# Expert layers: ScalarE takes the first silus and the second weights' high half ahead of the routing weights' copies, and layer 0's bias is filled in later

## The diff under test

In `router`, ScalarE does the two silus of chunk 0 and both parts of chunk 1's high half between the exponential and the copies to `Wb`; `step` leaves them out for chunk 0. In layer 0 the wait for two transfers moves ahead of the high half. VectorE doesn't wait for the copies in layer 0 until after its chunk 0, and its constants follow there. The half identity is made after the twelfth sum over the context instead of the fourth, and TensorE waits for it before it fills in the bias.

```diff
@@ -699,14 +699,6 @@
                         act.activation(dst[:, m, j * HT:(j + 1) * HT], ps[:, 2 * j + m, 0:HT], ACT.Copy)\
                             .then_inc(sem("xnT"), 1)
 
-            def router(r, f):
-                act.wait_ge(sem("r_shift"), ROUTERS.index(r) + 1)
-                act.activation(rp[:, 0:B * f.E], rp[:, 0:B * f.E], ACT.Exp).then_inc(sem("r_exp"), 1)
-                for j in range(2):
-                    act.wait_ge(sem("r_wT"), ROUTERS.index(r) * B + 4 * (j + 1))
-                    act.activation(Wb[:, j * HT:(j + 1) * HT], ps[:, 5 + j, 0:HT], ACT.Copy)\
-                        .then_inc(sem("w_ready"), 1)
-
             def weights_high(f, c, k, part):
 
                 a, z = ((0, f.cols), (f.cols, f.cols + D))[part]
@@ -723,6 +715,23 @@
                     act.wait_ge(sem("xnT"), xnT_count(f.norm))
                     act.activation(xhi[:, m, :], xnT[:, m, :], ACT.Copy).then_inc(sem("xhi"), 1)
 
+            def router(r, f):
+                act.wait_ge(sem("r_shift"), ROUTERS.index(r) + 1)
+                act.activation(rp[:, 0:B * f.E], rp[:, 0:B * f.E], ACT.Exp).then_inc(sem("r_exp"), 1)
+                for hf in range(2):
+                    if f.gated:
+                        act.wait_ge(sem(f.name + "_gu_done"), hf + 1)
+                        act.activation(sg[hf][:, :], ps[:, 2 * hf, 0:HT], ACT.Silu).then_inc(sem("ffn_silu"), 1)
+                if r == "l0":
+                    for n in (2, 3):
+                        act.wait_ge(sem(f"out_a{n}"), 64)
+                for part in range(2):
+                    weights_high(f, (1, 16), 1, part)
+                for j in range(2):
+                    act.wait_ge(sem("r_wT"), ROUTERS.index(r) * B + 4 * (j + 1))
+                    act.activation(Wb[:, j * HT:(j + 1) * HT], ps[:, 5 + j, 0:HT], ACT.Copy)\
+                        .then_inc(sem("w_ready"), 1)
+
             def first_weights(f):
                 for part in range(2):
                     weights_high(f, 0, 0, part)
@@ -740,14 +749,15 @@
                 def step(c, k, loads, unit=None):
 
                     for hf in range(2):
-                        if f.gated:
+                        begun = isinstance(c, int) and c == 0
+                        if f.gated and not begun:
                             act.wait_ge(sem(nm + "_gu_done"), 2 * c + (hf + 1))
                             act.activation(sg[hf][:, :], ps[:, 2 * hf, 0:HT], ACT.Silu).then_inc(sem("ffn_silu"), 1)
                         if hf:
                             high(c, 0)
                         elif not isinstance(c, int) or c:
                             high(c - 1, 1)
-                        if loads is not None:
+                        if loads is not None and not begun:
                             weights_high(f, (c + 1, loads), 1 - k, hf)
                         if unit is not None:
                             u, turn = unit
@@ -798,8 +808,6 @@
                 middle_part(n // 2, n % 2, split_a[n])
 
             router("l0", FFN0)
-            for n in (2, 3):
-                act.wait_ge(sem(f"out_a{n}"), 64)
 
             ffn(FFN0)
 
@@ -912,6 +920,7 @@
 
 
             pe.wait_ge(sem("ones_row"), 1)
+            pe.wait_ge(sem("half_ident"), 1)
             pe.wait_ge(sem("in_l0w"), 112)
             for j in range(4):
                 mm(ps[0:Q, j, :], onesr, brow, True, True)
@@ -940,7 +949,6 @@
                 mm(ps[:, k + 1, 0:D], adn[:, c, :], bdn, True, False)
                 mm(ps[:, k + 1, 0:D], awmat[:, :], mdn[:, c, :], False, True).then_inc(sem("lora"), 1)
 
-            pe.wait_ge(sem("half_ident"), 1)
             pe.wait_ge(sem("in_lora"), 5 * 16)
             pe.wait_ge(sem("in_blk"), 16 * 16)
             for m in range(DM):
@@ -1322,6 +1330,7 @@
                                               accum_out=wkv[:, u % DM, u // DM:u // DM + 1]))
                 if u == 3:
                     link(dve.tensor_reduce(csum, crow, AX.X, ALU.add))
+                if u == 11:
                     dve.wait_ge(sem("in_const"), 16)
                     dve.tensor_scalar(awmat[:, :], ident[:, :], 0.5, None, ALU.mult).then_inc(sem("half_ident"), 1)
                 if u == 4:
@@ -1447,7 +1456,8 @@
                     link(dve.tensor_reduce(w, o.rearrange("q b k e -> q b e k"), AX.X, ALU.add))
                 dve.tensor_copy(wrep.rearrange("q b (e r) -> q b e r", e=E), bc(w.unsqueeze(3), [Q, B, E, f.rep]))\
                     .then_inc(sem("r_wrep"), 1)
-                dve.wait_ge(sem("w_ready"), w_count(r))
+                if r != "l0":
+                    dve.wait_ge(sem("w_ready"), w_count(r))
                 if r == "l3r":
 
                     dve.wait_ge(sem("l3_gate"), 1)
@@ -1456,7 +1466,7 @@
                         add(dve.scalar_tensor_tensor(t, ps[:, 1 + 2 * hf, 0:HT], 0.9, t, ALU.add, ALU.mult))
                     ch.wait()
 
-            def ffn(f):
+            def ffn(f, aside=None):
                 nm = f.name
 
                 def unit(c, hf, weighted):
@@ -1492,6 +1502,8 @@
                 if f is FFN0:
                     for c in range(4):
                         step(c, c >= f.shared, (SPLIT_FIRST + c // 2, c % 2))
+                        if c == 0:
+                            aside()
                     turns = KEPT - SPLIT_FIRST - 2
                     with dve.Fori(0, turns) as i:
                         ch.enter(i, 0, 4)
@@ -1535,20 +1547,23 @@
             lows(6, 7)
             router("l0", FFN0)
 
-            dve.wait_ge(sem("merged"), 2 * FFN1.C)
-            dve.wait_ge(sem("lora_gate"), 1)
-            dve.wait_ge(sem("in_gate"), 80)
-            add(dve.scalar_tensor_tensor(gate[1][:, :, :], ps[:, 7, 300:316].rearrange("p (m e) -> p m e", m=DM), 2.0, gate[1][:, :, :], ALU.mult, ALU.add))
-            dve.wait_ge(sem("in_sim"), 64)
-            add(dve.tensor_scalar(awmat[:, :], ident[:, :], -1.0, 1.0, ALU.mult, ALU.add))
-            ch.wait()
-            link(dve.tensor_tensor(simb[:, :], simb[:, :], awmat[:, :], ALU.mult))
-            link(dve.tensor_tensor(simb[:, :], simb[:, :], ident[:, :], ALU.add))
-
-            dve.wait_ge(sem("aw_sig"), 1)
-            link(dve.memset(awmat[:, :], 0.2 / FFN3.rep))
-            link(dve.tensor_scalar(awmat[:, :], awmat[:, :], awcol[:, :], None, ALU.mult))
-            ffn(FFN0)
+            def constants():
+                dve.wait_ge(sem("w_ready"), w_count("l0"))
+                dve.wait_ge(sem("merged"), 2 * FFN1.C)
+                dve.wait_ge(sem("lora_gate"), 1)
+                dve.wait_ge(sem("in_gate"), 80)
+                add(dve.scalar_tensor_tensor(gate[1][:, :, :], ps[:, 7, 300:316].rearrange("p (m e) -> p m e", m=DM), 2.0, gate[1][:, :, :], ALU.mult, ALU.add))
+                dve.wait_ge(sem("in_sim"), 64)
+                add(dve.tensor_scalar(awmat[:, :], ident[:, :], -1.0, 1.0, ALU.mult, ALU.add))
+                ch.wait()
+                link(dve.tensor_tensor(simb[:, :], simb[:, :], awmat[:, :], ALU.mult))
+                link(dve.tensor_tensor(simb[:, :], simb[:, :], ident[:, :], ALU.add))
+
+                dve.wait_ge(sem("aw_sig"), 1)
+                link(dve.memset(awmat[:, :], 0.2 / FFN3.rep))
+                link(dve.tensor_scalar(awmat[:, :], awmat[:, :], awcol[:, :], None, ALU.mult))
+
+            ffn(FFN0, constants)
 
             def first_queries():
```

## The computation

```python
x = x + L0_xattn(layernorm(x), ctx);  x = x + L0_ffn(layernorm(x))   # 16 experts, top 4, and a shared one
x = x + L1_mha(layernorm(x), ctx);    x = x + L1_ffn(layernorm(x))   # 8 experts, top 2, LoRA
x = x + L2_attn(layernorm(x), ctx);   x = x + L2_ffn(layernorm(x))   # 32 experts, top 8, rerouted
x = x + L3_readout(layernorm(x), ctx); x = x + L3_ffn(layernorm(x))  # 32 slots, top 2, no silu

def _L0_ffn_ref(...):            # x: (800, 256); layers 1 and 2 have the same form
    scores = jax.nn.softmax(x @ gate_weight.T, axis=-1)
    topk_weight, topk_idx = jax.lax.top_k(scores, TOP_K)
    for e in range(N_EXPERTS):
        w_e = jnp.sum(jnp.where(topk_idx == e, topk_weight, 0.0), axis=-1)
        y = y + w_e[:, None] * _glu_ffn(x, gate_up_weights[e], down_weights[e])
    y = y + _glu_ffn(x, shared_gate_up, shared_down)

def _glu_ffn(x, gate_up, down):
    g, u = jnp.split(x @ gate_up.T, 2, axis=-1)
    return jax.nn.silu(g) * u @ down.T
```

## The kernel as it stood

| | |
|---|---|
| time, median of 3 runs | 1204.17 us (1203.23 to 1208.02) |
| time of the profiled execution | 1206.28 us |
| its span | 1204.5 us |
| TensorE busy | 1016.3 us (84%) |
| VectorE busy | 801.9 us (67%) |
| ScalarE busy | 512.1 us (43%) |
| GpSimd busy | 290.4 us (24%) |
| chain that ended last | TensorE 65%, VectorE 19%, issue 7%, GpSimd 3%, ScalarE 3% |

### One profiled run, no edit

One profiled execution on the slowest core, in us unless ns is written; L12 is line 12 of the kernel. 1 busy time (PEld: TensorE's weight loads), 2 busy tenths in 40 slices (PEclk: granted clock), 3 DMA queues, 4 the chain that ended last, 5 costly groups with the idle time before them and its releaser, 6 DMA issues.

```text
span 1204.5 us, 25746 instructions
## 1 busy us (share of the span) xinstructions
PE 1016.3 (84%) x8924; PEld 827.2 (69%) x8924; DVE 801.9 (67%) x1472; ACT 512.1 (43%) x1186; POOL 290.4 (24%) x448
## 2 busy tenths in 40 slices
PE   0597999996988999999978979995389999699967
PEld 0287999994666666766668945664389999556556
DVE  6987888888775788788825544443745555677734
ACT  1154656651665666666643411322044444223312
POOL 1132333430331333223332210002023232101021
PEclk9997999997788999999978989997689999899968
DMA  9654688750486778787411616980011214178301
GB/s 317 192 196 135 201 228 200 192 166 19 90 151 125 144 153 180 154 160 156 94 41 40 198 48 205 320 278 14 0 46 60 65 52 149 63 282 289 136 9 36
DMA packets 54866, 168.15 MB, mean 140 GB/s; under 512 B 10850, under 2 KB 29568, under 8 KB 49696
## 3 DMA queue, kind: packets, MB, share of 16 engines
q1 hardware_dynamic: 54816, 167.50, 50.9%
HBM read 145.77 MB, written 21.71 MB: 139 GB/s over the span
## 4 chain that ended last, share of the span: by engine, by line
PE 65%; DVE 19%; issue 7%; POOL 3%; ACT 3%; DMA 1%; DVEq 0%; SPq 0%; POOLq 0%; ACTq 0%
PE ps L911 62%; DVE sb_mx L1586 7%; POOL sb_wlo L547 3%; PE ps L1220 1%; DVE sb_xnT L1321 1%; DMA sb_arena<-in_ctxP 1%; DVE sb_stat L1268 1%; DVE sb_hlo L1478 1%; ACT sb_sg L745 1%; DVE sb_sg L1466 1%; DVE sb_x L1519 1%; PE ps L956 1%; ACT sb_xnT L699 0%; POOL sb_rstd L535 0%; DVE sb_xn L1282 0%
## 5 line engine op out<-in xcount | busy, mean ns | idle before, releaser
L1586 DVE TENSOR_REDUCE sb_mx<-ps 100x1 f32<-100x482 f32 x384 | 224.6, 651 | 66.7 <-PE ps L911 63.7
L547 POOL TENSOR_TENSOR sb_wlo<-sb_wraw,sb_whi 128x512 fp32r<-128x512 f32 (+1 forms) x122 | 135.6, 1113 | 333.2 <-DVE sb_hlo L1478 182.6
L911 PE MATMUL ps<-sb_arena 128*100 128x256 f32 (+10 forms) x660 | 188.1, 433 | 6.2 <-DVE sb_arena L1634 3.7
L911 PE MATMUL ps<-sb_xhi,sb_whi 128*128 128x400 f32 x472 | 171.0, 362 | 18.4 <-POOL sb_wlo L547 13.3
L911 PE MATMUL ps<-sb_xlo,sb_whi 128*128 128x400 f32 x472 | 167.7, 355 | 0.0
L911 PE MATMUL ps<-sb_xhi,sb_wlo 128*128 128x400 f32 x472 | 166.8, 353 | 0.0
L911 PEld LDWEIGHTS ps<-sb_arena 128*100 128x100 f32 (+4 forms) x660 | 106.6, 170 | 79.0 <-issue 52.2
L911 PE MATMUL ps<-sb_arena,sb_tail 96*100 96x482 bf16 x384 | 139.2, 418 | 22.4 <-DVE sb_mx L1586 18.9
L1466 DVE TENSOR_TENSOR sb_sg<-sb_sg,sb_Wb 128x400 f32<-128x400 f32 x108 | 71.0, 657 | 116.9 <-ACT sb_sg L745 116.9
L911 PE MATMUL ps<-sb_tail,sb_arena 97*128 97x100 bf16 (+3 forms) x2304 | 134.4, 230 | 3.8 <-issue 2.2
L745 ACT ACTIVATE sb_sg<-ps 128x400 f32<-128x400 f32 x114 | 57.6, 505 | 177.5 <-PE ps L911 177.4
(11 more groups left out here) (203 smaller groups left out, 1664.3 us busy)
## 6 DMA issues: line engine op xcount, KB each, us to landing
sb_arena<-in_ctxB SPq DMA_DIRECT2D x16, 1536.0 KB, 10.7
sb_arena<-in_ctxT SPq DMA_DIRECT2D x16, 1444.0 KB, 9.9
sb_wraw<-in_l_w SPq DMA_DIRECT2D x49, 384.0 KB, 3.1
sb_arena<-parts SPq DMA_DIRECT2D x32, 541.5 KB, 6.0
parts<-sb_arena SPq DMA_DIRECT2D x52, 270.8 KB, 3.9
sb_arena<-in_ctxP SPq DMA_DIRECT2D x18, 722.0 KB, 13.1
sb_arena<-in_ctxA SPq DMA_DIRECT2D x24, 512.0 KB, 8.5
sb_arena<-parts SPq DMA_DIRECT2D x32, 361.0 KB, 7.3
```

What stands on the lines that cost most here:

```text
L547: pool.tensor_tensor(wlo[k][:, a:z], wraw[k][:, a:z], whi[k][:, a:z], ALU.subtract)\
L911: return pe.matmul(o, l, r, start=start, stop=stop, **kw)
L1586: dve.tensor_reduce(mx[:, h % GRP, j:j + 1], ps[0:Q, j, 0:AW], AX.X, ALU.max).then_inc(sem("l1_amax"), 1)
```

## Measured

Change in run time: -0.39%.

The changed kernel took 1202.03 us (median of 20 runs, 1192.95 to 1209.09), the kernel before in the same comparison 1205.59 us (20 runs, 1202.09 to 1213.16): a ratio of 0.9961, 95% interval 0.9943 to 0.9979. It is faster by 0.3%, 3.6 us, which is under half of the 8 us forecast and outside the range. The slowest execution of the changed kernel is 4 us under the slowest of the kernel before, the fastest 9 us under the fastest. The execution that was profiled took 1205.82 us, the fourth slowest of the 20: it shows where time can be lost again.

A forecast was written before the change was run, and what follows sets the result against it. Bound where the change acts by TensorE's pause between chunks 0 and 1 of an expert layer; 3.8 - 1 + 1.4 + 2.6 + 2.3 - 0.4, about 8.7 us, less some slack, gave 1196 us, range 1192 to 1200.

The forecast's parts named there:

- That the chain runs through these pauses: TensorE's pauses between chunks 0 and 1 in layers 0, 1 and 2, 3.87, 3.83 and 3.83 us, all on the chain.
- Layer 0: First expert layer: products can start with the copies of the routing weights, about 3.8 us earlier.
- Layer 1: Expert layer 1: copies about 1.1 us later, then two VectorE products; chunk 1 starts near 641.4, about 1.4 us saved.
- Layer 2: Expert layer 2: VectorE's routing is long, everything else ready; chunk 1 starts near 875.9, about 2.6 us saved.
- Layer 3 with nothing: Expert layer 3 has no silu and waits for its gate: no gain.
- The step that failed is the clock's: Shorter pauses spare slow starts of TensorE: perhaps 1.3 us in layer 0, 1 in layers 1 and 2 together.
- That rest is paid back: Longer-pauses experiment, rival: TensorE's rest raises the granted clock later; 20 us or less lost, 1226 us or under; no chance given.
- VectorE's constants: Layer 0: constants of about 1.5 us now stand between VectorE's chunks 0 and 1, giving back about 1 us.
- The later bias fill: Bias fill starts near 43.8 instead of 38.8, lasts 7.1, ends just after VectorE's sums: a loss of 0.4 us.
- the moved work goes into time in which ScalarE waits: Expert layers: table, silus and high half move ahead of the routing weights' copies, into ScalarE's waiting time; no separate size.

## Looking back

### Why the prediction was only half right

**The main cause.** The kernel became faster, 1202.03 us against 1205.59, because TensorE starts chunk 1 of the expert layers earlier, since the silus' table load, the first silus and the second weights' high half no longer stand between the routing weights and the products. With all else of the change kept and only these pauses put back, the kernel took 1206.58 us, against 1205.07 for the kernel before and 1197.99 for the changed one on the same chip. The profiled executions won 6.9, 4.3 and 7.9 us in the three expert layers together (the last without the later bias fill).

**That the chain runs through these pauses** was right, and so were the sizes in the main. Layer 0: 3.8 us earlier forecast, 3.37 measured in one trace (107.30 to 103.93), 2.17 in another (105.13) and 3.71 in a third, of the change without the later bias fill (103.59). Layer 1: 1.4 forecast, 1.69 measured (642.80 to 641.11). Layer 2: 2.6 forecast, 2.40 measured (878.46 to 876.06), of which 1.72 were left at the layer's end: the granted clock is low there in both kernels (0.51 from 878.4 to 882 us before, 0.54 from 876 to 882 after), so the time won there is filled with products at half speed. Layer 3 with nothing was right as well: the lead went from 0.9 to 0.4 us over it.

**The step that failed is the clock's.** The prediction added 2.3 us to the gain, since shorter pauses would spare TensorE slow starts, and let the clock be the same everywhere else. On average the clock gave nothing: the median of the mean granted clocks is 0.925 in 20 executions of the changed kernel and 0.925 in 29 of the kernel before. In layer 0 the first trace shows the forecast part (granted clock 1.00 from 103.7 to 110.5 us, where it had been 0.50), a second trace of the same kernel shows none (0.53). In the attentions between the expert layers it took back 5.5 us in one trace of the changed kernel and 3.6 in the other, and in a third, of the change without the later bias fill, it gave 3.1. In those stretches the granted clock is either 0.50 or 1.00 at the same place of the program. One block of 115 products in the second attention had 0.50 in one trace of the changed kernel (from 516.3 us) and took 5.35 us; in the other it had 1.00 (from 518.9 us) and took 3.70. So of about 7 us that the expert layers won in the first trace, 5.5 were gone before the last layer, and 3.6 us are left between the medians. That half clock falls on products where it didn't before is shown at these places of the traces; that the medians lost their share in the same way is argued from them.

**This is also why one pair of traces can't size the change.** Among the 20 timed executions of the changed kernel, the fastest (1192.95 us) had the highest mean granted clock, 0.935, and the slowest (1209.09 us) the lowest, 0.920: 16 us for 0.015. The traced execution of the kernel before took 1206.28 us and that of the changed kernel 1205.82, both at a mean clock of 0.923: half a microsecond apart, where medians differ by 3.6. Seven later executions of the changed kernel had a median mean clock of 0.929 and took 1197.99 us, 7.1 under the kernel before. The Trainium skill, on the page TensorE: Matmul & The Clock Gate, section What's actually happening, calls the window in which TensorE's activity is watched free-running and says that it doesn't start anew with the kernel. The traces agree in so far as the same program got half clock at different places in two executions.

**Half clock is free under a pause and costs under work.** In layer 0 of the kernel before, 3.6 of 6.8 us at half clock lay in the pause. With the pause shortened the same stretch lies on products in the second trace, 6.21 us of TensorE's time instead of 3.20. A saved pause under half clock is then worth about half its length, by an estimate from these rows: of 2.17 us won at the start of chunk 1, 0.97 were left at the layer's end.

**That rest is paid back** would have been the other explanation of the small gain. It fell: with the kernel before's pauses lengthened by 25.2 us in all, it took 1236.65 us against 1204.47, which is 32 us and not less than 25. What stays open is whether the shorter pauses themselves make half clock in the third attention more likely. A stretch near 817 us is there in both traces of the changed kernel and in the one with the new order in layers 1 to 3 alone, and that attention lost 2.0, 2.0 and 3.6 us. The three kernels whose chunk 1 starts as before, and the new order without the later bias fill, lost nothing in it. But the kernel with the longer pauses lost 3.3 us there, with half clock on the same twelve products (2.26 us instead of 1.25), so it doesn't take shorter pauses. Eight traces don't separate cause from chance here.

**VectorE's constants** were forecast to cost 1 us between chunks 0 and 1 of layer 0. They stand on the chain from 107.00 to 108.53 us, and the next products that waited for what stands behind them, at 111.71 us, came after 0.68 us of idle time, which is the most that they can have cost there: less than forecast. **The later bias fill** was forecast at a loss of 0.4 us. The products behind it did come 0.4 us later (50.94 against 50.51 us), but the first attention's last products end at 85.31 against 85.29 us, so it was gone by then. The kernel with this part of the change alone took 1207.30 us against 1204.47, slower by 0.5 to 4.8 us, and no trace explains that.

**The mishap that the prediction didn't see** is GpSimd. It said that the moved work goes into time in which ScalarE waits, and didn't ask what the earlier high half releases. It releases GpSimd's low half, which in one trace began 0.02 us ahead of VectorE's last routing copy, and the copy took 1.79 us instead of 0.69; chunk 1 began 1.2 us later than in the first trace. There the two didn't meet, by luck: TensorE had half clock for longer in chunk 0 and released the second silu, which stands ahead of the high half, at 101.36 instead of 100.41 us. In a third trace the copy began 0.15 us ahead and kept its 0.69 us, and GpSimd's subtraction took 1.67 us instead of 1.26. By the Trainium skill, page GPSIMD Engine Reference, section 2. Architecture, GpSimd's read and write ports are shared with VectorE; the 1.79 and the 1.67 us agree. The table load itself took 1.28 us before and after; the page ScalarE: Activation LUTs, section What ACT_TABLE_LOAD costs, of the Trainium skill has about 1283 ns, and the trace agrees.

### What to carry to other kernels

An engine that idles ahead of a short serial piece (here 6.6 us of ScalarE ahead of the routing weights) is the place for everything behind that piece that doesn't depend on it; read from the chain, the pauses were sized to half a microsecond in the first trace. But carry a saving on TensorE's chain to the end of the program only with the granted clock of the stages behind it: compare milestones stage by stage, and take at least a dozen runs with their mean clock before a 0.5% change is called. And ask what the earlier piece releases: another engine's work may now meet the very routine that was to be waited for.

### What the runs showed of the hardware that was not expected

- About 31 us near the start of the second attention ran at a granted clock of 0.50 in the kernel before (285 to 305 us: 0.50; 305 to 316: 0.53), though TensorE was busy 11.00 of the last 11 us; in another execution the full clock was there from 305 us on, and TensorE did 191 matmuls there instead of 82.
- The spread between executions was wider with the change, 1192.95 to 1209.09 us in 20 runs, than in the kernel before, 1202.09 to 1213.16 in 20. With the pauses put back it was 1204.78 to 1209.62 in 12.
- A 100x1024 copy on VectorE took 0.69 us alone and 1.79 us beside a GpSimd subtraction of 128x512 that began 0.02 us ahead of it. When the copy began 0.15 us ahead, it took 0.69 us and the subtraction 1.67 instead of 1.26: of the two engines, the one that began first was not slowed.
